# A conditioned state-space block on one core: prologue and first turn put in another order, and W1 in plain fp32 for the first chunk

## The chip, the cores and the metric

The kernel runs on one core of a Trainium2 chip. The metric is the time of one execution in device microseconds, as the median of several runs. A profile of one execution is read beside it. Inside the core there are five queues that run at the same time and wait for each other through semaphores: PE (matrix products and transposes), DVE (vector work), ACT (activations and copies), POOL (a second, slower vector engine that does not read the accumulators of PE) and SP (which only issues transfers here). Each engine works through its own list of instructions strictly in the order in which they are written, so an instruction that waits holds up everything behind it on its engine.

## The reference, cut to what matters

`x` has 128 rows of 32 steps of 128 numbers, `cond` has 128 rows of 128 numbers. The block is

```
mod  = cond @ Wm + bm                      # six tables: shift_a, scale_a, gate_a, shift_ff, scale_ff, gate_ff
u    = ln(x) * (1 + scale_a) + shift_a
a    = s5(u)                               # a linear recurrence over the 32 steps with 32 complex states, plus D * u
y    = x + gate_a * a
cond2 = cond @ Wc + bc                     # scale_c, shift_c
v    = (ln(y) * (1 + scale_c) + shift_c) * (1 + scale_ff) + shift_ff
out  = y + gate_ff * (gelu(v @ W1 + b1) @ W2 + b2)
```

`W1` is 128 x 512, `W2` is 512 x 128, and everything is in fp32. The recurrence's own coefficients (an exponential, a sine and a cosine of 32 numbers, and a table `b_bar` made from them) are computed in the kernel too.

## The kernel before, in words

The 32 steps are cut into 8 chunks of 4 steps, so a chunk is a 128 x 512 tile. The whole program is written out by hand, engine by engine; there is no scheduler, and the order of the calls in the five blocks of the code is the order in which each engine works.

The prologue (about the first 20 us) loads the tables, makes the modulation tables with PE, and computes the recurrence's coefficients in a long string of tiny DVE instructions. After it the work on a chunk `c` goes through these steps, named by the functions in the code:

- `raw1`, `mean1` (DVE) and `rstd_of(0, c)` (POOL) give the mean and the inverse deviation of `x`; `norm1` (ACT, four instructions) makes the normalised `n1`; `turn_n` (PE, four transposes) puts it by feature into the bank `p_t1`; `scale_input` (DVE) writes it, scaled, as `uT`.
- `state_inputs`, `state_carried` (PE) and `state(c, 0)`, `state(c, 1)` (DVE) run the recurrence in two pairs of steps; `state_outputs` (PE) writes the result into the bank `p_c`.
- `gate_state`, `add_state` (DVE) give `y1`, with a skip part added. For chunks 0 and 1 the skip part is multiplied into `p_c` by PE (`early_skip_shift`, `early_skip`); from chunk 2 on POOL makes it (`shift_x`, `scale_skip`, `add_skip`).
- `raw2`, `mean2` (DVE), `rstd_of(1, c)` (POOL) and, from chunk 2 on, `norm2` (ACT), `scale_w` (DVE), `shift_w` (POOL) give the second normalised input `w`. For chunks 0 and 1 DVE alone makes it (`scale_early_w`, `shift_early_w`).
- `turn_w` (PE, four transposes) turns `w` into the bank `p_t2`. `high_v` (ACT) copies it out rounded to fp32r as `v_hi`; `low_v` (DVE) writes the remainder `v_lo`.
- `hidden(f, c)` for f = 0 to 3 multiplies a quarter of `W1` with it. `W1` is split once in the same way, into `w1_hi` (ACT) and `w1_lo` (DVE, `low_w1`, four instructions), and a tile is the sum of three fp32r products: low by high, high by high, high by low. `gelu` (ACT) takes the tile to `h`, `feed_forward(f, c)` (PE, four plain fp32 products of 128 x 128) multiplies it with `W2`, and `add_ff` (DVE) makes the output, which SP stores.

The products of chunk `c` are called turn `c` below. In a turn of the loop, PE does `hidden` 0 and 1, the bias, `state_inputs(c+2)`, `feed_forward` 0, `state_carried(c+2)`, `feed_forward` 1, `state_outputs(c+2)`, `hidden` 2 and 3, `turn_w(c+1)`, `feed_forward` 2, `turn_n(c+3)`, `feed_forward` 3: it works on three chunks at once. Turn 0 is written out apart, in an order of its own, and so is what precedes it. `warm` is a product of two constant tiles into a bank that nobody reads.

## Time and profile before

| | |
|---|---|
| median of 3 runs | 117.62 us (116.52 to 118.38) |
| the profiled execution | 117.5 us, of which the span of the trace is 115.8 us |
| busy in the span | PE 101.5 us, DVE 77.7, POOL 68.0, ACT 55.5 |
| mean granted clock of PE | 0.981 of full speed |

The span runs from the first instruction to the last; 1.7 us of the execution lie outside it. Busy time of PE counts a product until its modelled end, so two products that overlap in the pipeline share time, and the distance from one start to the next tells what a product costs in a stream. An fp32 product appears in the rows as two instructions. The products of `hidden(0, c)` start turn c, so the distances between these starts show how long a turn takes.

### The profile page before, as it was taken

Reading aid. Unit: us, or ns where it says so; the run is one execution under the profiler, and the core shown is the slowest. Engines: PE = TensorE matmul, PEld = TensorE weight load, DVE = VectorE, ACT = ScalarE, POOL = GpSimd, SP = SyncE. Lnnn points to the kernel's source line nnn. Section 1 sums busy time; section 2 is a strip of 40 time slices with the busy share of each in tenths; the row PEclk is TensorE's granted clock in tenths of the full one; section 3 lists DMA queues with packets and bytes.
Section 4 is the critical chain, followed back from the end, with each engine's and each line's share of the span. In section 5 each row is a group of like instructions: output and inputs, shape, how many; then the busy total and the mean of one; then the engine's idle time right before and its main releaser. Section 6 shows DMA issues by size and latency. Waiting matters only on the chain.

```text
span 115.8 us, 2043 instructions
## 1 busy us (share of the span) xinstructions
PE 101.5 (88%) x656; PEld 88.0 (76%) x656; DVE 77.7 (67%) x304; ACT 55.5 (48%) x123; POOL 68.0 (59%) x122
## 2 busy tenths in 40 slices
PE   4998879499998994596998999999999999699970
PEld 4882567299886982584996889899998988688860
DVE  5489987970999469968766898695596478207032
ACT  0513954800366621844278629538665453663220
POOL 3848469152195754899997997999739705220000
PEclk9999999959999999999999999999999999999998
DMA  1669840000000000020020002002000200200202
GB/s 49 185 192 279 278 178 0 6 3 0 0 0 0 0 6 3 16 78 0 0 91 0 6 0 91 0 0 91 6 0 0 91 3 0 91 6 0 91 0 91
DMA packets 4660, 5.57 MB, mean 48 GB/s; under 512 B 1189, under 2 KB 2473, under 8 KB 4650
## 3 DMA queue, kind: packets, MB, share of 16 engines
q1 hardware_dynamic: 4168, 5.25, 13.7%
q10 hardware_dynamic: 290, 0.20, 0.6%
q8 instruction: 5, 0.08, 0.3%
q14 instruction: 5, 0.04, 0.1%
q0 software_dynamic: 192, 0.01, 0.1%
HBM read 3.35 MB, written 2.10 MB: 47 GB/s over the span
## 4 chain that ended last, share of the span: by engine, by line
PE 54%; DVE 19%; POOL 10%; ACT 7%; DMA 3%; issue 3%; SPq 2%; DVEq 0%; ACTq 0%; POOLq 0%
PE p_y L967 18%; PE p_c L904 5%; DVE raw_stats L429 4%; PE p_h L937 4%; PE p_h L933 4%; PE p_h L934 4%; PE p_t L833 4%; DMA x_sb<-in_x_dram 3%; PE p_y L837 3%; POOL rstd L273 3%; ACT n L752 3%; PE p_b L882 2%; PE p_b L883 2%; POOL x_shifted L288 2%; PE p_b L867 2%
## 5 line engine op out<-in xcount | busy, mean ns | idle before, releaser
L766 ACT ACTIVATE h<-p_h,b_col 128x512 f32<-128x512 f32 x32 | 21.9, 685 | 31.6 <-PE p_h L937 31.6
L967 PE MATMUL p_y<-w_sb,h 128*128 128x128 f32 x240 | 32.2, 278 | 1.6 <-ACT h L766 1.5
L967 PEld LDWEIGHTS p_y<-w_sb,h 128*128 128x128 f32 x240 | 29.1, 192 | 2.9 <-ACT h L766 2.8
L273 POOL TENSOR_TENSOR rstd<-var_eps,minus_half 128x4 f32<-128x4 f32 x16 | 16.8, 1049 | 0.2
L933 PE MATMUL p_h<-v_hi,w_lo 128*128 128x512 f32 x32 | 14.7, 458 | 0.0
L267 POOL TENSOR_SCALAR var_eps<-mean_var 128x4 f32<-128x4 f32 x16 | 3.9, 244 | 17.8 <-DVE mean_var L436 17.1
L742 ACT ACTIVATE n<-x_sb,norm_bias,rstd 128x128 f32<-128x128 f32 x32 | 13.1, 483 | 0.6 <-POOL norm_bias L278 0.6
L937 PE MATMUL p_h<-v_lo,w_hi 128*128 128x512 f32 x32 | 12.6, 395 | 0.0
L934 PE MATMUL p_h<-v_hi,w_hi 128*128 128x512 f32 x32 | 12.6, 394 | 0.0
L752 ACT ACTIVATE n<-y,norm_bias,rstd 128x128 f32<-128x128 f32 x24 | 9.8, 481 | 3.6 <-POOL norm_bias L278 3.6
L340 POOL TENSOR_TENSOR w<-w_part,shift 128x512 f32<-128x512 f32 x6 | 7.6, 1271 | 5.5 <-DVE w_part L603 5.5
L581 DVE TENSOR_TENSOR z<-p_b,shift_state 128x128 f32<-128x128 f32 x15 | 4.3, 285 | 9.2 <-PE p_b L883 7.7
L588 DVE TENSOR_TENSOR p_c<-p_c,gate_a 128x512 f32<-128x512 f32 x8 | 5.6, 698 | 6.1 <-PE p_c L904 6.1
L760 ACT CAST v_hi<-p_t 128x512 fp32r<-128x512 f32 x8 | 4.6, 581 | 8.7 <-PE p_t L833 8.7
L630 DVE TENSOR_TENSOR v_lo<-p_t,v_hi 128x512 fp32r<-128x512 f32 x8 | 5.4, 673 | 5.1 <-ACT v_hi L760 5.1
L904 PE MATMUL p_c<-cT_pair,z 128*128 128x256 f32 x32 | 8.5, 389 | 0.2 <-DVE z L581 0.2
L603 DVE TENSOR_TENSOR w_part<-n,scale 128x512 f32<-128x512 f32 x6 | 6.9, 1150 | 2.3 <-ACT n L752 2.3
L288 POOL TENSOR_TENSOR x_shifted<-x_sb,skip_shift 128x512 f32<-128x512 f32 x6 | 7.7, 1278 | 1.3 <-DVE w L621 1.3
L833 PE MATMUL p_t<-ident,n 128*128 128x128 f32 x32 | 6.5, 292 | 2.0 <-ACT n L742 1.6
L305 POOL TENSOR_TENSOR skip<-skip_part,x_shifted 128x512 f32<-128x512 f32 x6 | 7.6, 1274 | 0.9 <-POOL skip_part L296 0.5
L296 POOL TENSOR_TENSOR skip_part<-n,skip_scale 128x512 f32<-128x512 f32 x6 | 8.1, 1357 | 0.0
L882 PE MATMUL p_b<-uT,bT 128*128 128x128 f32 x30 | 6.0, 281 | 1.9 <-DVE uT L573 1.9
(216 smaller groups left out, 204.0 us busy)
## 6 DMA issues: line engine op xcount, KB each, us to landing
x_sb<-in_x_dram SPq DMA_DIRECT2D x8, 256.0 KB, 5.7
out_dram<-y SPq DMA_DIRECT2D x7, 256.0 KB, 2.0
w_sb<-in_L_cond_W_dram SPq DMA_DIRECT2D x2, 256.0 KB, 4.5
wmod<-in_L_cond_Wm_dram SPq DMA_DIRECT2D x1, 256.0 KB, 3.8
out_dram<-y SPq DMA_DIRECT2D x2, 128.0 KB, 1.8
wmod<-in_L_cond_Wm_dram ACTq DMA_DIRECT2D x1, 128.0 KB, 2.3
wmod<-in_L_cond_Wc_dram SPq DMA_DIRECT2D x1, 128.0 KB, 3.0
cond_sb<-in_cond_dram ACTq DMA_DIRECT2D x1, 64.0 KB, 1.9
```

The lines of the kernel that those rows point to most:

```text
L273: pool.tensor_tensor(rstd[k][:, c, :], var_eps[k][:, c, :], minus_half[:, :], ALU.pow) \
L288: pool.tensor_tensor(steps(x_shifted[:, s, :]), steps(x_sb[:, c, :]), over_steps(skip_shift), ALU.add) \
L742: nc.scalar.activation(n1[:, c % 4, at], x_sb[:, c, at], ACT.Identity, bias=norm_bias[0][:, c, j:j + 1], scale=rstd[0][:, c, j:j + 1]) \
L752: ins = nc.scalar.activation(n2[:, c % RING, at], y1[:, c, at], ACT.Identity, bias=norm_bias[1][:, c, j:j + 1], scale=rstd[1][:, c, j:j + 1])
L766: nc.scalar.activation(h[:, c % 2, f, :], p_h[f % 2][:, :], ACT.Gelu_apprx_tanh, bias=b1_col[:, f:f + 1]).then_inc(h_ready, 1)
L833: return pe.transpose(dst, src, ident[0:k, 0:k])
L882: pe.matmul(inputs[:, at], bT[:, :], by_pair[:, k, 0, :], start=True, stop=False)
L904: last = pe.matmul(p_c[:, 2 * k * D:2 * (k + 1) * D], z[:, c, k, :], cT_pair[:, :], start=(c >= EARLY), stop=(c >= EARLY or k == PAIRS - 1))
L933: pe.matmul(p_h[f % 2][:, :], w1_lo[:, tile], hi, start=True, stop=False)
L934: pe.matmul(p_h[f % 2][:, :], w1_hi[:, tile], hi, start=False, stop=False)
L937: pe.matmul(p_h[f % 2][:, :], w1_hi[:, tile], lo, start=False, stop=True).then_inc(w1_done, 1)
L967: ins = pe.matmul(ff_bank[:, j * D:(j + 1) * D], h[:, c % 2, f, j * NB:(j + 1) * NB], w2_sb[:, f, :], start=False, stop=(f == NF - 1 and j ...
```

## The change

- **Prologue, PE**: `early_skip(0, [0])` stood ahead of the two products for `shift_state`; it now stands behind `state_inputs(0)`. Six of the ten `warm` products ahead of chunk 1's recurrence are gone. `turn_n(2)` and `early_skip(1, ...)` move ahead of `turn_w(0)`.
- **ACT**: the three copies for the second modulation move ahead of `bT`, and `norm1(1)` ahead of the copies that wait for the last modulation product. `norm1(2)` now stands ahead of `high_v(0)` instead of behind the first two `gelu`, and `w1_hi` and `b2_hi` behind `norm1(2)`.
- **DVE**: the four instructions of `low_w1` leave the place ahead of `gate_state(0)` and become one instruction of 128 x 512 behind `state(2, 1)`. `raw1(2)` and `mean1(2)` come in their place. `scale_input(1)` and `scale_input(2)` move up, `low_v(0)` is dropped.
- **POOL**: the second modulation is cut in two, `rstd_of(0, 2)` moves ahead of `rstd_of(1, 0)`, and the skip parts of chunks 2 and 3 (`shift_x`, `scale_skip`, `add_skip`) move ahead of `rstd_of(1, 1)` and `rstd_of(1, 2)`. In the loop `shift_x` stands ahead of `rstd_of(0, ...)` instead of behind it.
- **Chunk 0's hidden tiles**: `high_v(0)` writes an unrounded copy `v_first`, and `hidden(f, 0)` is one plain fp32 product of `W1` as loaded with it. From chunk 1 on the three fp32r products stay.
- **Turn 0, PE**: `state_inputs(2)` moves from behind `hidden(3, 0)` to behind `hidden(1, 0)`, and `state_carried(2)`, `turn_w(1)` and `state_outputs(2)` follow it up.

```diff
             carry_matrices()
+            second_scale()
             rstd_of(0, 1)
-            second_modulation()
+            second_shift()
+            rstd_of(0, 2)
             rstd_of(1, 0)
             pool.wait_ge(w_ready, 1)
             skip_tables()
-            rstd_of(0, 2)
-            rstd_of(0, 3)
-            rstd_of(1, 1)
-            pool.wait_ge(w_ready, 2)
             shift_x(2)
             scale_skip(2)
             add_skip(2)
+            rstd_of(1, 1)
+            rstd_of(0, 3)
+            pool.wait_ge(w_ready, 2)
+            shift_x(3)
+            scale_skip(3)
+            add_skip(3)
             rstd_of(1, 2)
             rstd_of(0, 4)
-            shift_x(3)
...
             state(0, 0)
+            raw_stats_of(0, 2, [0, 1])
             state(0, 1)
-            for f in range(NF):
-                low_w1(f)
+            raw_stats_of(0, 2, [2, 3])
+            mean1(2)
             gate_state(0)
...
+            scale_input(1)
             scale_early_w(0)
-            scale_input(1)
             shift_early_w(0)
             state(1, 0)
-            raw1(2)
+            scale_input(2)
             state(1, 1)
-            low_v(0)
-            mean1(2)
...
             def hidden(f, c):
...
+                if c == 0:
+                    pe.matmul(p_h[f % 2][:, :], w1_sb[:, tile], v_first[:, :], start=True, stop=True) \
+                      .then_inc(w1_done, 1)
+                    return
                 pe.matmul(p_h[f % 2][:, :], w1_lo[:, tile], hi, start=True, stop=False)
                 pe.matmul(p_h[f % 2][:, :], w1_hi[:, tile], hi, start=False, stop=False)
...
             turn_n(1)
+            early_skip_shift(1)
             warm(p_y[0], 4)
-            early_skip_shift(1)
-            warm(p_y[0], 6)
             state_inputs(1)
+            turn_n(2)
+            early_skip(1, range(STEPS))
             turn_w(0)
             state_carried(1)
-            early_skip(1, range(STEPS))
 
             hidden(0, 0)
             state_outputs(1)
             hidden(1, 0)
+            state_inputs(2)
             ff_bias(0)
             feed_forward(0, 0)
-            feed_forward(1, 0)
-            turn_n(2)
+            state_carried(2)
             hidden(2, 0)
             hidden(3, 0)
-            state_inputs(2)
+            feed_forward(1, 0)
+            turn_w(1)
             feed_forward(2, 0)
-            state_carried(2)
-            turn_w(1)
+            state_outputs(2)
             feed_forward(3, 0)
-            state_outputs(2)
             turn_n(3)
```

Three places of the new order are shown as rows of the program, before and after. The first is PE from `turn_n(1)` (the transposes of `n`) to the last instruction ahead of `hidden(0, 0)`; L837 before and L841 after are the `warm` products, L915 and L921 `early_skip_shift(1)`, L919 and L925 `early_skip(1)`. Before:

```order
L833 MATMUL p_t<-ident,n 128x128 x4
L837 MATMUL p_y<-ident 128x128 x4
L915 MATMUL p_c<-d_diag,shift1T 128x128 x4
L837 MATMUL p_y<-ident 128x128 x6
L882 MATMUL p_b<-uT,bT 128x128
L883 MATMUL p_b<-uT,bT_odd 128x128
L867 MATMUL p_b<-z,carry 128x128
```

Behind these rows stand the second pair of `state_inputs(1)`, `turn_w(0)`, `state_carried(1)` and `early_skip(1)`. After, at the same place:

```order
L837 MATMUL p_t<-ident,n 128x128 x4
L921 MATMUL p_c<-d_diag,shift1T 128x128 x4
L841 MATMUL p_y<-ident 128x128 x4
L888 MATMUL p_b<-uT,bT 128x128
L889 MATMUL p_b<-uT,bT_odd 128x128
L873 MATMUL p_b<-z,carry 128x128
```

Behind these stand the second pair of `state_inputs(1)`, then `turn_n(2)`, `early_skip(1)`, `turn_w(0)` and `state_carried(1)`. Six `warm` products have gone, and the transposes of chunk 2 and the skip products of chunk 1 now precede the transposes of `w`.

The second place is ACT from the copy of `b1_col` (`b_col`) to `high_v(0)`, whose row is the last one. Before:

```order
L795 COPY b_col<-p_y 128x4
L797 ACTIVATE scale_ff<-p_h 128x128
L798 ACTIVATE scale_c<-p_h 128x128
L799 COPY shift_c<-p_h 128x128
L801 CAST w_hi<-w_sb 128x512
L802 COPY gate_ff<-p_h 128x128
L804 COPY shift<-p_y 128x128
L805 ACTIVATE scale<-p_y 128x128
L807 CAST b_hi<-b_rows 1x128
L808 CAST b_hi<-b_rows 1x128
L742 ACTIVATE n<-x_sb,norm_bias,rstd 128x128 x4
L760 CAST v_hi<-p_t 128x512
```

After:

```order
L803 COPY b_col<-p_y 128x4
L804 COPY gate_ff<-p_h 128x128
L745 ACTIVATE n<-x_sb,norm_bias,rstd 128x128 x4
L807 COPY shift<-p_y 128x128
L808 ACTIVATE scale<-p_y 128x128
L745 ACTIVATE n<-x_sb,norm_bias,rstd 128x128 x4
L811 CAST w_hi<-w_sb 128x512
L813 CAST b_hi<-b_rows 1x128
L814 CAST b_hi<-b_rows 1x128
L764 COPY v_first<-p_t 128x512
```

`norm1(1)` (the first group of four) no longer stands behind the two copies that wait for the last modulation product, and `norm1(2)` (the second group) has come ahead of `high_v(0)`.

The third place is DVE from `state(0, 0)` to `shift_early_w(0)`, which makes the first `w`. Before:

```order
L581 TENSOR_TENSOR z<-p_t,shift_state 128x128
L581 TENSOR_TENSOR z<-p_b,shift_state 128x128
L557 TENSOR_TENSOR w_lo<-w_sb,w_hi 128x128 x4
L588 TENSOR_TENSOR p_c<-p_c,gate_a 128x512
L596 TENSOR_TENSOR y<-p_c,x_sb 128x512
L429 BN_STATS raw_stats<-y 128x6 x4
L436 BN_AGGR mean_var<-raw_stats 128x2 x4
L612 SCALAR_TENSOR_TENSOR w_part<-y,mean_var,scale 128x128 x4
L573 TENSOR_TENSOR uT<-p_t,scale1T 128x512
L621 SCALAR_TENSOR_TENSOR w<-w_part,rstd,shift 128x128 x4
```

After:

```order
L585 TENSOR_TENSOR z<-p_t,shift_state 128x128
L435 BN_STATS raw_stats<-x_sb 128x6 x2
L585 TENSOR_TENSOR z<-p_b,shift_state 128x128
L435 BN_STATS raw_stats<-x_sb 128x6 x2
L442 BN_AGGR mean_var<-raw_stats 128x2 x4
L592 TENSOR_TENSOR p_c<-p_c,gate_a 128x512
L600 TENSOR_TENSOR y<-p_c,x_sb 128x512
L435 BN_STATS raw_stats<-y 128x6 x4
L442 BN_AGGR mean_var<-raw_stats 128x2 x4
L577 TENSOR_TENSOR uT<-p_t,scale1T 128x512
L616 SCALAR_TENSOR_TENSOR w_part<-y,mean_var,scale 128x128 x4
L625 SCALAR_TENSOR_TENSOR w<-w_part,rstd,shift 128x128 x4
```

The split of `W1` has left this place, chunk 2's statistics have come into it, and `scale_input(1)` (`uT`) stands ahead of the scaling of `w` instead of between its two halves.

## Rows read from the trace of the kernel before

**Rows 1.** The page: busy us, share of the span and instructions of each engine.

```profile
PE 101.5 (88%) x656; PEld 88.0 (76%) x656; DVE 77.7 (67%) x304; ACT 55.5 (48%) x123; POOL 68.0 (59%) x122
```

**Rows 2.** Windows, all engines: stretch, busy time by engine, PE's granted clock, DMA.

```profile
23.00:24.00 1.00, 1.00 (x5) 1.00 (x6) 1.00 (x4) 0.00 (x0) 1.00 (x1) 0.50 0.00 0
```

**Rows 3.** Timeline of PE, 18 to 31 us: start, duration, instruction, idle before.

```profile
18.22 1.13 PE L904 MATMUL p_c<-cT_pair,z 128*128 128x256 f32 x4
19.62 0.59 PE L842 MATMUL p_y<-rows,ones 128*128 128x256 f32 x2
21.84 1.54 PE L833 MATMUL p_t<-ident,n 128*128 128x128 f32 x4 [1.62 <-ACT n L742]
23.17 1.91 PE L837 MATMUL p_y<-ident 128*128 128x128 f32 x8
24.87 1.67 PE L915 MATMUL p_c<-d_diag,shift1T 128*128 128x128 f32 x8
26.38 1.50 PE L837 MATMUL p_y<-ident 128*128 128x128 f32 x12
28.84 0.60 PE L833 MATMUL p_t<-ident,w 128*128 128x128 f32 x4
30.52 0.48 PE L933 MATMUL p_h<-v_hi,w_lo 128*128 128x512 f32 x1
```

**Rows 4.** Timeline of ACT, 21 to 30 us.

```profile
21.20 1.65 ACT L742 ACTIVATE n<-x_sb,norm_bias,rstd 128x128 f32<-128x128 f32 x4
29.47 0.59 ACT L760 CAST v_hi<-p_t 128x512 fp32r<-128x512 f32 x1 [6.63 <-PE p_t L833]
```

**Rows 5.** Timeline of POOL, 16 to 24 us.

```profile
16.69 0.23 POOL L267 TENSOR_SCALAR var_eps<-mean_var 128x4 f32<-128x4 f32 x1 [0.46 <-DVE mean_var L436]
18.32 0.20 POOL L278 TENSOR_TENSOR norm_bias<-neg_mean,rstd 128x4 f32<-128x4 f32 x1
19.58 0.58 POOL L334 TENSOR_TENSOR shift<-shift_ff,shift2a 128x128 f32<-128x128 f32 x1
22.91 1.21 POOL L273 TENSOR_TENSOR rstd<-var_eps,minus_half 128x4 f32<-128x4 f32 x1
```

**Rows 6.** Timeline of DVE, 18 to 26 us.

```profile
18.43 1.42 DVE L557 TENSOR_TENSOR w_lo<-w_sb,w_hi 128x128 fp32r<-128x128 f32 x4 [0.27 <-ACT w_hi L801]
19.77 0.69 DVE L588 TENSOR_TENSOR p_c<-p_c,gate_a 128x512 f32<-128x512 f32 x1
23.67 0.68 DVE L573 TENSOR_TENSOR uT<-p_t,scale1T 128x512 f32<-128x512 f32 x1
24.27 1.13 DVE L621 SCALAR_TENSOR_TENSOR w<-w_part,rstd,shift 128x128 f32<-128x128 f32 x4
```

**Rows 7.** The chain that ended last, three pieces: start, duration, what.

```profile
67.11 0.89 PE p_y L967 x8
68.00 0.23 PE p_h L933
...
77.73 0.23 PE p_h L933
```

**Rows 8.** Timeline of PE: starts of turns 1, 2 and 3, and a wait in turn 1.

```profile
42.26 0.47 PE L933 MATMUL p_h<-v_hi,w_lo 128*128 128x512 f32 x1
54.39 0.66 PE L833 MATMUL p_t<-ident,w 128*128 128x128 f32 x4 [1.06 <-POOL w L340]
57.03 0.48 PE L933 MATMUL p_h<-v_hi,w_lo 128*128 128x512 f32 x1
67.76 0.48 PE L933 MATMUL p_h<-v_hi,w_lo 128*128 128x512 f32 x1
```

**Rows 9.** Turn 1 on ACT and POOL, timelines: norm2(2) and shift_w(2).

```profile
46.86 1.65 ACT L752 ACTIVATE n<-y,norm_bias,rstd 128x128 f32<-128x128 f32 x4 [2.93 <-POOL norm_bias L278]
53.06 1.28 POOL L340 TENSOR_TENSOR w<-w_part,shift 128x512 f32<-128x512 f32 x1
```

**Rows 10.** Line 603 (scale_w): count, shortest/median/longest ns, first and last start.

```profile
L603 DVE TENSOR_TENSOR w_part<-n,scale x6: 694/1178/1473, 49.1 to 99.8; 128x512 f32<-128x512 f32 x6
```

More of the change, by code:

```diff
@@ L135, in conditioned_s5_block @@
         w = sb("w", [NB, RING, CW])
+        v_first = sb("v_first", [D, CW])
         v_hi = sb("v_hi", [D, RING, CW], F32R)
@@ L386, in _ @@
             add_skip(2)
+            rstd_of(1, 1)
[4 more added lines that the diff above has]
+            add_skip(3)
             rstd_of(1, 2)
             rstd_of(0, 4)
-            shift_x(3)
             for i in range(1, NC):
-                if i + 2 < NC:
+                if i >= 2 and i + 2 < NC:
                     scale_skip(i + 2)
@@ L395, in _ @@
                     shift_w(i + 1)
+                if i + 3 < NC:
+                    shift_x(i + 3)
                 if i + 4 < NC:
                     rstd_of(0, i + 4)
-                if i + 3 < NC:
-                    shift_x(i + 3)
                 if i + 2 < NC:
@@ L552, in _, with low_w1 @@
                                      ALU.mult, ALU.subtract).then_inc(b_bar_ready, 1)
-            def low_w1(f):
-                tile = slice(f * D, (f + 1) * D)
-                if f == 0:
-                    dve.wait_ge(w1_hi_ready, 1)
-                dve.tensor_tensor(w1_lo[:, tile], w1_sb[:, tile], w1_hi[:, tile].bitcast(F32), ALU.subtract) \
+            def low_w1():
+                dve.wait_ge(w1_hi_ready, 1)
+                dve.tensor_tensor(w1_lo[:, :], w1_sb[:, :], w1_hi[:, :].bitcast(F32), ALU.subtract) \
                    .then_inc(w1_split, 1)
@@ L691, in _ @@
             mean2(1)
+            state(2, 0)
             scale_early_w(1)
-            scale_input(2)
             shift_early_w(1)
-            state(2, 0)
             state(2, 1)
+            low_w1()
             low_v(1)
@@ L759, in high_v @@
                     act.wait_ge(w1_done, NF * (c - RING + 1))
-                nc.scalar.copy(v_hi[:, c % RING, :], p_t2[:, :]).then_inc(v_hi_ready, 1)
+                into = v_first[:, :] if c == 0 else v_hi[:, c % RING, :]
+                nc.scalar.copy(into, p_t2[:, :]).then_inc(v_hi_ready, 1)
             def gelu(f, c):
@@ L799, in _ @@
             nc.scalar.copy(shift_c[:, :], p_h[1][:, 3 * D:4 * D]).then_inc(ff_tables_ready, 1)
-            act.wait_ge(w1_landed, 16)
-            nc.scalar.copy(w1_hi[:, :], w1_sb[:, :]).then_inc(w1_hi_ready, 1)
+            act.wait_ge(bT_in_psum, 1)
+            nc.scalar.copy(bT_odd[:, 1, :], p_t2[:, even]).then_inc(bT_ready, 1)
+            nc.scalar.copy(bT[:, :], p_t2[:, 0:2 * R]).then_inc(bT_ready, 1)
+            act.wait_ge(shift_state_in_psum, 1)
+            nc.scalar.copy(shift_state[:, :], p_h[0][:, 0:NB]).then_inc(shift_state_ready, 1)
+            act.wait_ge(cT_zeroed, 1)
+            act.wait_ge(cT_in_psum, 1)
+            nc.scalar.activation(cT_pair[even, 0:D], p_y[0][even, 0:D], ACT.Identity, scale=c_sign[even, :])
+            nc.scalar.activation(cT_pair[odd, D:2 * D], p_y[0][odd, 0:D], ACT.Identity, scale=c_sign[odd, :])
+            nc.scalar.copy(b1_col[:, :], p_y[0][:, D:D + NF]).then_inc(cT_ready, 1)
             nc.scalar.copy(gate_ff[:, :], p_h[1][:, D:2 * D]).then_inc(gate_ff_ready, 1)
+            norm1(1)
             act.wait_ge(mod_a_in_psum, 1)
@@ L805, in _ @@
             nc.scalar.activation(scale1[:, :], p_y[1][:, D:2 * D], ACT.Identity, bias=1.0).then_inc(skip_parts_ready, 1)
+            norm1(2)
+            act.wait_ge(w1_landed, 16)
+            nc.scalar.copy(w1_hi[:, :], w1_sb[:, :]).then_inc(w1_hi_ready, 1)
             act.wait_ge(b2_landed, 32)
@@ L808, in _ @@
             nc.scalar.copy(b2_hi[32:33, :], b2_rows[32:33, :]).then_inc(b2_hi_ready, 1)
-            norm1(1)
             high_v(0)
@@ L812, in _ @@
             gelu(1, 0)
-            norm1(2)
             gelu(2, 0)
             gelu(3, 0)
+            high_v(1)
             norm1(3)
-            high_v(1)
             for i in range(1, NC):
@@ L1007, in _ @@
             last.then_inc(bT_in_psum, 1)
-            pe.wait_ge(uT_ready, 1)
-            early_skip(0, [0])
             pe.wait_ge(bT_ready, 2)
@@ L1015, in _ @@
             state_inputs(0)
-            early_skip(0, [1])
+            early_skip(0, [0])
             state_carried(0)
-            early_skip(0, [2, 3])
+            early_skip(0, [1, 2, 3])
             state_outputs(0)
```

23 lines of the change are left out of this document (9 added, 14 removed).

## The prediction, made before the changed kernel was timed

> **What bounds the kernel now.** I read the page first, then PE's timeline, then the chain of waits, then the other engines' timelines at each place where PE waits. The page says that PE is busy for 88% of the span and no other engine for more than 67% [rows 1], so the time is PE's work plus PE's waits. The chain shows where PE is full: from turn 3 on it runs from product to product, and one turn costs 77.73 - 68.00 = 9.7 us [rows 7]. Turns 1 and 2 are longer: turn 1 starts at 42.26, turn 2 at 57.03, turn 3 at 67.76, so they take 14.8 and 10.7 us [rows 8]. That is 6.1 us of waiting above two full turns. And turn 0 starts only at 30.52, though the first chunk's recurrence was through PE when `state_outputs(0)` ended at 18.22 + 1.13 = 19.35 [rows 3]. The change works on these two stretches alone, so I follow the starts of turns 0, 1, 2 and 3 and leave what comes after turn 3 as it is.
>
> **Before turn 0: 30.52 becomes 26.4.** Three strands meet here.
>
> DVE. `gate_state(0)` starts at 19.77, not at 19.35, because the four pieces of `low_w1` occupy 18.43 to 19.85 [rows 6]. They leave. Chunk 2's statistics, which take their place, go into gaps around `state(0, 1)` and I let them end before 19. Moving `early_skip(0, [0])` (one fp32 product, 0.22) behind the first recurrence product brings that chain forward by 0.2, so `gate_state(0)` starts at about 19.15, 0.6 earlier. `scale_input(1)` started 3.9 us after `gate_state(0)` with `scale_early_w(0)` (about 1.06) between [rows 6]; without it, it starts 2.84 after, at 22.0, and `uT` is there at 22.65 instead of 24.35. `scale_early_w(0)` then ends at 23.75. The power that the second half needs ended at 22.91 + 1.21 = 24.12 [rows 5] and comes 0.6 earlier too, at 23.5. So `w` of chunk 0 ends at 24.9, against 24.27 + 1.13 = 25.4 [rows 6].
>
> POOL and ACT. `rstd_of(0, 1)` ran from 16.69 to 18.52 [rows 5], 1.83 us, yet `norm1(1)` started at 21.20 [rows 4], behind copies that wait for the last modulation product (ended at 20.21 [rows 3]). After the change one table product stands ahead of `rstd_of(0, 1)`; its inputs are ready early, so it costs 0.1 at most, and `norm1(1)` runs from 18.7 to 20.35. Then POOL has the other two table products (1.1, the last ended 20.16, 1.6 after `rstd_of(0, 1)` with all three between [rows 5]) and `rstd_of(0, 2)`, 1.83, until 21.6, and `norm1(2)` ends at 23.25. Behind it on ACT, ahead of `high_v(0)`, stand `w1_hi` and `b2_hi`. I give them 1.3 and they end at 24.6, before they could hold up `high_v(0)` at 25.8. `rstd_of(1, 0)` behind them on POOL waits for its statistics at 21.9 anyway.
>
> PE. The modulation product ends near 20.0, the fourth piece of `n1` comes at 20.35, and `turn_n(1)` ends at 20.75. Before, PE waited 1.62 us for `n1` and then took 1.3 us for four transposes that came one by one [rows 3]. Then follow `early_skip_shift(1)` and four `warm`, four fp32 products each, 0.89 per four at full clock [rows 7]: 22.5. Before, the same eight products ran at the half clock: the granted clock was 0.50, the lower of its two levels, from 23 to 24 us [rows 2], and they took 24.87 - 23.17 = 1.7 and 26.38 - 24.87 = 1.5 [rows 3], 1.4 us more than at full clock; the six further `warm` that go are another 1.3. I assume full clock now, since PE has no hole comparable to the one that began at 20.2. `state_inputs(1)` starts with `uT` at 22.7 and takes five products, 1.1; `turn_n(2)` 0.44; `early_skip(1)` 0.89; so `turn_w(0)` starts at 25.15, 0.2 after `w` is ready and 3.7 before its old start at 28.84 [rows 3]. The copy `v_first` starts at 25.8 instead of 29.47 and takes 0.59 [rows 4]. `hidden(0, 0)` starts at 26.4: **4.1 us gained**.
>
> **Turn 0: 11.74 becomes about 11.6.** A plain fp32 tile of 128 x 512 has no row. Its nearest rows are the fp32 products of 128 x 128, four in 0.89 us, and the fp32r part of 128 x 512, 0.23 [rows 7]. Four times the columns of the first give 0.89; the low bound is the three parts that it replaces, 0.69. I take 0.89, since type and columns agree: four tiles cost 0.8 us more. The bound is worth 0.8 the other way. `turn_n(2)` (0.44) has moved out, and two waits shrink: `uT` of chunk 2 is written before turn 0, and nothing waits for `low_v(0)`. I set the turn at 11.6, which puts turn 1 at 38.0: 0.15 more gained. Plain fp32 as such gains nothing here: the split of `W1` ended at 19.85 and was never waited for; its use is the DVE time above.
> DVE must also deliver: `w` of chunk 1 at 33.9, `turn_w(1)` starting at 34.3. Then comes `low_w1` as one instruction. Its nearest rows are line 603, also two fp32 tiles of 128 x 512 from SBUF: 0.69 at the shortest, 1.47 at the longest [rows 10]; four pieces took 1.42. Even 1.47 ends at 35.5, when the rounded copy for `low_v(1)` arrives. It is hidden either way; if that cover went it would cost up to 0.8.
>
> **Turn 1: 14.8 becomes 12.45.** The longest waits before were for chunk 3's `uT` and states, and 1.06 for `w` of chunk 2 [rows 8]. In the new turn 0 `state_outputs(2)` comes one `feed_forward` (0.89) earlier, and DVE's string behind it too. I place `uT` at 40.4 (PE is ready at 39.6), the first state of chunk 3 at 43.9 (PE at 42.5), the second at 45.4 behind `scale_w(2)`, whose `n2` comes at 43.35 instead of 46.86 + 1.65 = 48.5 [rows 9]. These are waits of 0.8, 1.4 and 0.4, 2.6 in all. The fourth wait goes: `shift_w(2)` ran at 53.06 [rows 9] behind three skip instructions of POOL, which now run in turn 0 and at the start of turn 1. From `state_outputs(3)` on there are 5 us of work, so turn 2 starts at 50.45: **2.3 gained**.
>
> **Turn 2: 10.7 becomes 9.95**, a full turn and 0.2 of a wait: POOL has its skip work behind it, where before it was late for `norm2(3)`. **0.8 gained.** From turn 3 on nothing is gained: PE is full there already. The order of `shift_x` and `rstd_of(0, ...)` in POOL's loop changes nothing as long as PE is full.
>
> **The sum.** 4.1 + 0.15 + 2.3 + 0.8 = 7.35 us. The profiled execution is 117.5, of which 115.8 is the span; 117.5 - 7.35 = 110.15. The median shown is 0.1 above that execution, so I predict **110.2 us**.
>
> **The rule on shared ports.** Line 603 takes 0.69 to 1.47 us for the same shape [rows 10]; its first instruction, in turn 1, ran beside POOL's skip work and is among the long ones.
> The Trainium skill, in GPSIMD Engine Reference, Key points, says that POOL shares its SBUF interfaces with the vector engine and contends with instructions that have two SBUF inputs. By that rule the trace agrees, and `scale_w(2)` would now be short.
> In the sum I kept 1.47 for it. If it takes 0.69, the third wait above (0.4) vanishes, and the time is 109.8. I give this a part of the forecast's chance, as below.
>
> **Rivals.**
> - *The clock falls again.* PE still meets short holes at 20.4, 22.5 and 25.8, with transposes around them. For it: before, the clock fell after a hole of 1.6 us and four spaced transposes. Against: no such hole is left. Price: the 1.4 us of before, at the same kind of work: 111.6. Chance 0.12.
> - *The waits of turns 1 and 2 stay.* POOL now stands in `scale_skip(3)` until `norm1(3)` is done, which on ACT comes behind `high_v(1)`, and `rstd_of(1, 2)`, `norm2(2)` and `scale_w(2)` queue behind it. I have POOL idle there for 1.5 us and still in time. If each of these comes 2 to 3 us later than I place it, only 4.25 is kept: 113.4. Chance 0.15.
> - *Slower than before: the half clock stays.* The six `warm` that go were the last of the ten, and it is around them that the clock came back. Without them PE could stay at half clock through the sparser turn 0. From `early_skip_shift(1)` to turn 1 PE has some 15 us of work; each us of it at half clock costs another. It decides at 7.4 us of such work, twice and more what ran slow before (eight products and what lies beside them); through all of it, less 1 us of waits, the time is 110.2 + 14 = 124. Against: PE gets denser, not sparser. Chance 0.03.
> - *109.8 by the shared ports*: chance 0.15. My own sum: 0.55.
>
> **Numbers.** These cases lie between 109.8 and 113.4, but for the slow one. The fp32 tile's low bound takes 0.8 off the sum, and I allow 0.2 to 0.5 for waits placed by hand: 108.8 to 113.6. Faster by over 2% (which is about what a measurement of this kernel can tell from no change) means below 115.3. All cases but the last are there, except that of the 0.27 of the first two rivals I put 0.05 on both coming together: 110.2 + 1.4 + 3.2 = 114.8, and a little more of either passes 115.3. So faster 0.92, same 0.05, slower 0.03.
>
> **What would show it.** Right: PE's clock at 1.00 throughout 20 to 27 us; `hidden(0, 0)` near 26.4 and the first fp32r `hidden` of chunk 1 near 38; line 603's successor short at its first instruction or not; the distance from turn 1 to turn 2 near 12.5 and no wait for POOL's `w` in it; turn 3 onwards 9.7 each. Wrong: half-clock products before turn 0, `turn_w(0)` waiting behind `turn_n(2)` for `norm1(2)`, or a long wait for chunk 3's states in turn 1.

## The result, and the profile after

The changed kernel takes **109.98 us** in the median of four executions (109.95 to 110.67), beside 117.07 us of four of the kernel before on the same chip (116.52 to 118.38): a ratio of 0.942, with a 95% interval of 0.935 to 0.950. I had forecast 110.2, in a range of 108.8 to 113.6. The profiled execution took 109.95, with a span of 108.2; before it was 117.5 with a span of 115.8.

Each turn is found by the first product of its `hidden(0, i)` in PE's timeline:

| | before | forecast | after | gained by then |
|---|---|---|---|---|
| turn 0 starts | 30.52 | 26.4 | 26.36 | 4.16 |
| turn 1 starts | 42.26 | 38.0 | 38.29 | 3.97 |
| turn 2 starts | 57.03 | 50.45 | 50.46 | 6.57 |
| turn 3 starts | 67.76 | 60.4 | 60.18 | 7.58 |
| from there to the end of the span | 48.04 | the same | 48.02 | 7.6 |

The page, which answers to [rows 1]. PE's busy time fell by 3.7 us, the span by 7.6, so the rest is time in which PE no longer waits; PE's share rose from 88% to 90%:

```profile
PE 97.8 (90%) x640; PEld 84.8 (78%) x640; DVE 75.2 (70%) x300; ACT 55.3 (51%) x123; POOL 67.6 (62%) x122
```

PE's clock in the stretch of [rows 2], by the windows; it was 0.50 and is 1.00:

```profile
23.00:24.00 1.00, 1.00 (x12) 1.00 (x11) 0.96 (x5) 0.94 (x3) 0.35 (x1) 1.00 0.00 0
```

PE's timeline, which answers to [rows 3] and [rows 8] (start, duration, instruction, idle before):

```profile
19.82 0.65 PE L837 MATMUL p_t<-ident,n 128*128 128x128 f32 x4
20.64 1.16 PE L921 MATMUL p_c<-d_diag,shift1T 128*128 128x128 f32 x8 [0.17 <-DVE y L600]
21.64 1.06 PE L841 MATMUL p_y<-ident 128*128 128x128 f32 x8
22.54 0.49 PE L888 MATMUL p_b<-uT,bT 128*128 128x128 f32 x2
...
25.09 0.60 PE L837 MATMUL p_t<-ident,w 128*128 128x128 f32 x4
...
26.36 1.13 PE L942 MATMUL p_h<-v_first,w_sb 128*128 128x512 f32 x2 [0.45 <-ACT v_first L764]
...
31.91 0.49 PE L873 MATMUL p_b<-z,carry 128*128 128x128 f32 x2 [0.47 <-DVE z L585]
...
38.29 0.47 PE L945 MATMUL p_h<-v_hi,w_lo 128*128 128x512 f32 x1
...
40.69 0.49 PE L888 MATMUL p_b<-uT,bT 128*128 128x128 f32 x2 [0.53 <-DVE uT L577]
...
44.16 0.49 PE L873 MATMUL p_b<-z,carry 128*128 128x128 f32 x2 [1.20 <-DVE z L585]
...
47.88 0.60 PE L837 MATMUL p_t<-ident,w 128*128 128x128 f32 x4
...
50.46 0.48 PE L945 MATMUL p_h<-v_hi,w_lo 128*128 128x512 f32 x1
...
60.18 0.48 PE L945 MATMUL p_h<-v_hi,w_lo 128*128 128x512 f32 x1
```

The reader is to see three things. The 1.62 us of waiting for `n1` is gone: the four transposes stand directly behind the modulation products, at 19.82. `early_skip_shift(1)` and the four `warm` (four fp32 products each, of which a row counts every one twice) run at full clock, 1.0 and 0.9 from one start to the next, where they had taken 1.7 and 1.5. And turn 1 has two waits left, 0.53 and 1.20, none of them for POOL's `w`.

ACT's timeline, beside [rows 4] and [rows 9]: `norm1(1)` at 18.44 instead of 21.20, the copy of `v` at 25.72 instead of 29.47, `norm2(2)` at 42.36 instead of 46.86:

```profile
18.44 1.65 ACT L745 ACTIVATE n<-x_sb,norm_bias,rstd 128x128 f32<-128x128 f32 x4 [1.03 <-POOL norm_bias L279]
...
25.72 0.59 ACT L764 COPY v_first<-p_t 128x512 f32<-128x512 f32 x1 [1.77 <-PE p_t L837]
...
42.36 1.65 ACT L755 ACTIVATE n<-y,norm_bias,rstd 128x128 f32<-128x128 f32 x4 [2.40 <-POOL norm_bias L279]
```

DVE's timeline, beside [rows 6] and [rows 10]: `gate_state(0)` at 19.16, `scale_input(1)`, which ends at 22.49, the second instruction of `split_b2` at 27.64, `gate_state(1)` behind it, `low_w1` in one piece, and `scale_w(2)`:

```profile
19.16 0.70 DVE L592 TENSOR_TENSOR p_c<-p_c,gate_a 128x512 f32<-128x512 f32 x1 [0.44 <-PE p_c L910]
...
21.83 0.66 DVE L577 TENSOR_TENSOR uT<-p_t,scale1T 128x512 f32<-128x512 f32 x1
...
27.64 1.26 DVE L568 TENSOR_TENSOR b_split<-b_rows,b_hi 1x128 fp32r<-1x128 f32 x1
28.94 0.70 DVE L592 TENSOR_TENSOR p_c<-p_c,gate_a 128x512 f32<-128x512 f32 x1
29.67 0.69 DVE L600 TENSOR_TENSOR y<-p_c,x_sb 128x512 f32<-128x512 f32 x1
...
34.63 0.68 DVE L561 TENSOR_TENSOR w_lo<-w_sb,w_hi 128x512 fp32r<-128x512 f32 x1
...
44.04 0.73 DVE L607 TENSOR_TENSOR w_part<-n,scale 128x512 f32<-128x512 f32 x1
```

POOL's timeline: the skip work of chunk 2 now stands beside turn 0, and `shift_w(2)` comes at 44.85, waiting for DVE, where [rows 9] had it at 53.06 behind POOL's own work:

```profile
27.48 1.28 POOL L297 TENSOR_TENSOR skip_part<-n,skip_scale 128x512 f32<-128x512 f32 x1
28.91 1.27 POOL L306 TENSOR_TENSOR skip<-skip_part,x_shifted 128x512 f32<-128x512 f32 x1
...
44.85 1.27 POOL L343 TENSOR_TENSOR w<-w_part,shift 128x512 f32<-128x512 f32 x1 [0.62 <-DVE w_part L607]
```

### The profile page after: what moved, and what is told of

Its sections match the earlier page's. It is cut to its first block, busy times and chain, and to the rows that moved or that the text cites. A ratio compares the mean times of both kernels' runs of the same rounds, so it can differ in the third digit from the quotient of the medians.

```text
span 108.2 us, 2008 instructions
## 1 busy us (share of the span) xinstructions
PE 97.8 (90%) x640; PEld 84.8 (78%) x640; DVE 75.2 (70%) x300; ACT 55.3 (51%) x123; POOL 67.6 (62%) x122
## 4 chain that ended last, share of the span: by engine, by line
PE 66%; DVE 21%; ACT 3%; DMA 3%; issue 2%; SPq 2%; DVEq 0%; ACTq 0%
PE p_y L979 23%; PE p_c L910 6%; PE p_t L837 6%; PE p_h L945 5%; PE p_h L949 5%; PE p_h L946 5%; DVE raw_stats L435 5%; PE p_b L873 3%; DMA x_sb<-in_x_dram 3%; PE p_b L888 2%; PE p_b L889 2%; DVE p_c L592 2%; DVE y L600 2%; SPq L216 2%; PE p_c L925 2%
## 5 line engine op out<-in xcount | busy, mean ns | idle before, releaser
L945 PE MATMUL p_h<-v_hi,w_lo 128*128 128x512 f32 x28 | 12.7, 455 | 0.0
L949 PE MATMUL p_h<-v_lo,w_hi 128*128 128x512 f32 x28 | 11.0, 394 | 0.0
L946 PE MATMUL p_h<-v_hi,w_hi 128*128 128x512 f32 x28 | 11.0, 394 | 0.0
L634 DVE TENSOR_TENSOR v_lo<-p_t,v_hi 128x512 fp32r<-128x512 f32 x7 | 4.7, 667 | 4.5 <-ACT v_hi L764 4.5
L873 PE MATMUL p_b<-z,carry 128*128 128x128 f32 x30 | 6.1, 284 | 1.7 <-DVE z L585 1.7
L435 DVE BATCH_NORM_STATS2 raw_stats<-x_sb 128x6 f32<-128x128 f32 x32 | 7.3, 278 | 0.1
L435 DVE BATCH_NORM_STATS2 raw_stats<-y 128x6 f32<-128x128 f32 x32 | 7.0, 281 | 0.3
```

Of the source, the lines that this page charges most:

```text
L435: ins = dve.bn_stats(raw_stats[k][:, c, j, :], src[:, c, j * D:(j + 1) * D])
L873: return pe.matmul(p_b[:, k * NB:(k + 1) * NB], carry[:, :, :].rearrange("r k p -> r (k p)"), before, start=False, stop=True)
L945: pe.matmul(p_h[f % 2][:, :], w1_lo[:, tile], hi, start=True, stop=False)
L946: pe.matmul(p_h[f % 2][:, :], w1_hi[:, tile], hi, start=False, stop=False)
L949: pe.matmul(p_h[f % 2][:, :], w1_hi[:, tile], lo, start=False, stop=True).then_inc(w1_done, 1)
```

## The experiments

Theory: `n1` in time is the larger half of the gain before turn 0, POOL's skip work that of turns 1 and 2, and plain fp32 is worth almost nothing. Rivals: the gain before turn 0 comes from the clock or from the `warm` products that left; or from the work that plain fp32 takes off DVE.

**How they are compared.** Two things vary from one execution to the next of the same program. The first product on `b_bar` starts anywhere from 14.05 to 14.91 us, and all that follows moves with it: in three traces of one course, the changed kernel's two and the one without its four `warm`, it starts at 14.11, 14.33 and 14.80, and the time less that start is 95.84, 95.85 and 95.86. So in the traces I count from there. And PE's clock falls to 0.50 for a while in some executions. The table gives the distance of the start of turn 0, and of the bias products (`ff_bias`) of turns 1, 2 and 3, from that first product.

| kernel | turn 0 | bias 1 | bias 2 | bias 3 | clock in the early part |
|---|---|---|---|---|---|
| before | 16.25 | 29.46 | 44.24 | 54.97 | 0.50 near 23 to 26 |
| before, eight more warm | 14.72 | 27.95 | 42.70 | 53.41 | full |
| before, fp32 part alone | 14.73 | 27.95 | 42.65 | 53.37 | full |
| before, norm1(1) earlier alone | 14.18 | 27.39 | 42.17 | 52.88 | 0.50 near 16 to 19 |
| after | 12.25 | 25.66 | 37.82 | 47.55 | full |
| after, a second time | 12.24 | 25.64 | 37.82 | 47.54 | full |
| after, norm1 late again | 14.29 | 27.22 | 39.38 | 49.10 | full |
| after, four warm out | 12.25 | 25.66 | 37.84 | 47.56 | full |
| after, fp32r parts in chunk 0 | 12.36 | 25.82 | 38.02 | 47.76 | full |
| after, POOL's skip work late again | 13.77 | 27.17 | 41.10 | 51.84 | 0.50 near 16 to 19 |
| after, split_b2 earlier | 12.25 | 25.11 | 37.29 | 47.02 | full |
| after, turn 1 reordered | 12.25 | 25.66 | 37.33 | 47.05 | full |
| after, both of these | 12.25 | 25.10 | 36.77 | 46.50 | full |

**One move done alone: `norm1(1)` earlier.** From the kernel before, on ACT:

```diff
             nc.scalar.copy(gate_ff[:, :], p_h[1][:, D:2 * D]).then_inc(gate_ff_ready, 1)
+            norm1(1)
             act.wait_ge(mod_a_in_psum, 1)
...
-            norm1(1)
             high_v(0)
```

> The kernel before with one move alone: norm1(1) on ACT ahead of the copies that wait for the last modulation product. My theory (PE's late start of turn 0 came mostly from norm1(1) standing behind those copies, with the fall of the clock as its consequence): PE's clock stays at 1.00 from 20 to 27 us, turn 0 starts at 27.0 instead of 30.5 (uT of chunk 1 is ready only at 24.35, which now ends last), and the time is 114.1. Rival that the clock falls all the same, since ten warm products and four spaced transposes are what PE has there: 115.5. Rival that the gain of the whole change is the plain fp32 first chunk: 117.5.

Measured: 114.9 us (114.25 to 115.41, four), ratio 0.980 (0.971 to 0.988), between the 114.1 of my theory and the 115.5 of the rival. In the profiled execution the clock fell, but not where it had fallen before. The windows show it at 0.50 from 16 to 18 us, and full from 22 to 24:

```profile
16.00:18.00 2.00, 2.00 (x11) 2.00 (x11) 0.71 (x6) 1.10 (x6) 1.46 (x4) 0.50 0.11 41
...
22.00:24.00 2.00, 2.00 (x21) 2.00 (x20) 1.83 (x11) 0.63 (x3) 0.23 (x1) 1.00 0.00 0
```

By then `state_outputs(0)` is 1.5 us later than in the kernel before (5.47 after the first product on `b_bar`, beside 3.95), and still turn 0 starts 2.1 earlier than before. With the hole gone, PE keeps its clock at 20 to 26. Behind all ten `warm` it still waits 0.26 for `uT` of chunk 1, so in this order they hold nothing up:

```profile
25.50 0.49 PE L882 MATMUL p_b<-uT,bT 128*128 128x128 f32 x2 [0.26 <-DVE uT L573]
```

**Plain fp32 alone.** From the kernel before: chunk 0 multiplied in plain fp32, `low_w1` as one piece in turn 0, `low_v(0)` gone; the order of everything else kept.

```diff
-            for f in range(NF):
-                low_w1(f)
             gate_state(0)
...
-            low_v(0)
...
             state(2, 1)
+            low_w1()
...
+                if c == 0:
+                    pe.matmul(p_h[f % 2][:, :], w1_sb[:, tile], v_first[:, :], start=True, stop=True)
```

> The kernel before with the other part alone: chunk 0's hidden tiles in plain fp32, low_w1 as one instruction behind state(2, 1), low_v(0) dropped, no other move. My theory: gate_state(0) starts 0.4 earlier, but turn 0 still starts near 30.5, because PE is held by n1 of chunk 1 and then by the half clock; the four tiles cost 0.8 us more: 118 (117.5 to 118.3). Rival that the fp32 part carries the gain through DVE's freed 1.4 us: turn 0 starts 1 to 1.4 us earlier and the time is 116.1 to 116.5, or less.

Measured: 117.06 us (116.53 to 118.46, ten), ratio 0.999 (0.993 to 1.004): nothing gained or lost. The profiled execution kept its clock, and shows the kernel before as it is without the fall. PE's timeline:

```profile
22.36 1.39 PE L831 MATMUL p_t<-ident,n 128*128 128x128 f32 x4 [1.62 <-ACT n L739]
23.59 1.06 PE L835 MATMUL p_y<-ident 128*128 128x128 f32 x8
...
25.38 1.50 PE L835 MATMUL p_y<-ident 128*128 128x128 f32 x12
26.72 0.39 PE L882 MATMUL p_b<-uT,bT 128*128 128x128 f32 x2
```

The same hole of 1.62 us, and no half clock behind it. From `turn_n(1)` on PE does not wait until turn 0 starts at 29.60, though DVE has `uT` of chunk 1 ready at 24.51:

```profile
23.83 0.68 DVE L572 TENSOR_TENSOR uT<-p_t,scale1T 128x512 f32<-128x512 f32 x1
```

So here, other than with `norm1(1)` early, the six `warm` at 25.38 stand in the way of `state_inputs(1)`. The DVE time that `low_w1` gives back brings nothing, since `n1` is late. The 0.8 us that I expected four fp32 tiles to add does not show either: from turn 0 to the bias product of turn 1 it takes 13.22, as before (13.21).

**Plain fp32 undone.** From the changed kernel: the rounded `W1`, `low_w1` and `low_v(0)` back ahead of their first use, chunk 0 in three parts.

```diff
             mean1(2)
+            low_w1()
             gate_state(0)
...
+            low_v(0)
             raw1(3)
...
-                if c == 0:
-                    pe.matmul(p_h[f % 2][:, :], w1_sb[:, tile], v_first[:, :], start=True, stop=True) \
-                      .then_inc(w1_done, 1)
-                    return
```

> The changed kernel with chunk 0 back in three fp32r products, w1_hi on ACT ahead of norm1(1), low_w1 (one instruction) on DVE ahead of gate_state(0), low_v(0) behind state(1, 1); every other move stays. My theory (plain fp32 costs PE 0.7 us and saves DVE the split and low_v): the three parts give PE 0.7 back and cost DVE 0.25 to 0.9 ahead of gate_state(0) and 0.7 in turn 0: 110.6 (110.0 to 111.4). Rival that the fp32 first chunk is where the gain comes from: 113 or more.

Measured: 110.42 us (110.29 to 110.87, four), ratio 0.942 (0.934 to 0.951); in the table 0.11 later at turn 0 and 0.21 at turn 3. `low_w1` in one piece takes 0.72 on DVE and sets `gate_state(0)` to 19.56. Counted from the first product on `b_bar`, which starts at 14.39 here and at 14.11 in the changed kernel, that is 0.12 later:

```profile
18.92 0.72 DVE L561 TENSOR_TENSOR w_lo<-w_sb,w_hi 128x512 fp32r<-128x512 f32 x1
19.56 0.68 DVE L592 TENSOR_TENSOR p_c<-p_c,gate_a 128x512 f32<-128x512 f32 x1
```

This trace shows one thing more, in `split_b2`: its first instruction, a copy with one input that takes 0.18 in the kernel before, lasts 0.73 and ends with POOL's `scale_skip(2)`, and the subtraction behind it takes its 0.28:

```profile
28.53 0.73 DVE L567 CAST b_split<-b_hi 1x128 fp32r<-1x128 f32 x1
29.29 0.28 DVE L568 TENSOR_TENSOR b_split<-b_rows,b_hi 1x128 fp32r<-1x128 f32 x1
...
27.91 1.28 POOL L297 TENSOR_TENSOR skip_part<-n,skip_scale 128x512 f32<-128x512 f32 x1
```

**`norm1(1)` and `norm1(2)` late again.** From the changed kernel, on ACT:

```diff
-            norm1(1)
             act.wait_ge(mod_a_in_psum, 1)
...
-            norm1(2)
-            act.wait_ge(w1_landed, 16)
-            nc.scalar.copy(w1_hi[:, :], w1_sb[:, :]).then_inc(w1_hi_ready, 1)
...
             nc.scalar.copy(b2_hi[32:33, :], b2_rows[32:33, :]).then_inc(b2_hi_ready, 1)
+            norm1(1)
+            norm1(2)
+            act.wait_ge(w1_landed, 16)
+            nc.scalar.copy(w1_hi[:, :], w1_sb[:, :]).then_inc(w1_hi_ready, 1)
             high_v(0)
```

> The changed kernel with norm1(1) on ACT back behind the modulation copies and the rounding of b2, norm1(2) and w1_hi behind it; nothing else changes. My theory: norm1(1) runs from about 21.1 to 22.8 instead of 18.4 to 20.1, and everything on PE from turn_n(1) on is 2.1 to 2.4 us later. By this delay alone the time is 112.1; if PE's clock falls to half as it did before the change (PE again has a hole from 20 us on), the same products cost about 1.4 us more: 113.5. The granted clock of 20 to 28 us tells the two apart.

Measured: 113.28 us (112.29 to 113.88, four), ratio 0.964 (0.957 to 0.970). The execution of 112.29 kept its clock (mean 0.999), the other three did not (0.983 to 0.985, 113.3 and more); so the two answers that the expectation set against each other both occur. In the one without the fall turn 0 is 2.04 later, and PE waits for `n1` first:

```profile
22.46 1.40 PE L837 MATMUL p_t<-ident,n 128*128 128x128 f32 x4 [1.77 <-ACT n L745]
```

That is the hole again. By the bias product of turn 1 1.56 of it is left: PE no longer waits in turn 0, where the changed kernel waits 0.47 for a state of chunk 2. The starts of the other three executions are not on record, so their distance from the 112.29 is not the price of a fall.

**The four `warm` out.** From the changed kernel:

```diff
             early_skip_shift(1)
-            warm(p_y[0], 4)
             state_inputs(1)
```

> The changed kernel without its four warm products ahead of state_inputs(1). They fill 0.9 us in which PE waits for uT of chunk 1 (ready at 22.5). If the clock holds without them: 110.0, turn 0 still starts at 26.4. If the clock falls because of the hole of 0.9 us (the rival in which the warm products keep it up): products at 0.50 ahead of turn 0, turn 0 starts at about 27.8, 111.4.

Measured: 110.66 us (110.25 to 110.67, four), ratio 0.941 (0.935 to 0.947). The clock is full (0.999 and above as the mean of every execution), and all distances are those of the changed kernel. PE merely waits where it had warmed:

```profile
23.23 0.49 PE L888 MATMUL p_b<-uT,bT 128*128 128x128 f32 x2 [0.74 <-DVE uT L577]
```

**POOL's skip work late again.** From the changed kernel:

```diff
             pool.wait_ge(w_ready, 2)
-            shift_x(3)
-            scale_skip(3)
-            add_skip(3)
             rstd_of(1, 2)
             rstd_of(0, 4)
+            shift_x(3)
             for i in range(1, NC):
-                if i >= 2 and i + 2 < NC:
+                if i + 2 < NC:
```

> The changed kernel with POOL's skip part of chunk 3 (shift_x, scale_skip, add_skip) put back behind rstd_of(1, 2) and rstd_of(0, 4), as it was; nothing else changes. My theory: shift_w(2) waits for them on POOL again, PE waits about 1.2 us for w of chunk 2 in turn 1, and norm2(3) comes late in turn 2: turn 1 is 13.4 us or more instead of 12.2, turn 2 about 11 instead of 9.7, the time 112.4 (111.5 to 113.2). Rival that turns 1 and 2 got shorter only because turn 0 started earlier: 110.0.

Measured: 113.85 us (113.03 to 114.41, four), ratio 0.970 (0.961 to 0.980); its execution at full clock is the one of 113.03, inside the range that I had given, the median above it. From bias product to bias product turn 1 becomes 1.77 longer and turn 2 1.01, 2.8 us together. PE's timeline of it has the wait for POOL's `w` again, one of 0.44 for the second state of chunk 3, and one in turn 2:

```profile
47.57 1.13 PE L908 MATMUL p_c<-cT_pair,z 128*128 128x256 f32 x4 [0.44 <-DVE z L583]
...
51.16 0.66 PE L835 MATMUL p_t<-ident,w 128*128 128x128 f32 x4 [1.07 <-POOL w L343]
...
58.47 1.16 PE L977 MATMUL p_y<-w_sb,h 128*128 128x128 f32 x8 [0.56 <-ACT h L768]
```

POOL's timeline says why `w` is late there. `shift_w(2)` stands behind two instructions of the skip of chunk 3:

```profile
46.72 1.72 POOL L297 TENSOR_TENSOR skip_part<-n,skip_scale 128x512 f32<-128x512 f32 x1
48.58 1.30 POOL L306 TENSOR_TENSOR skip<-skip_part,x_shifted 128x512 f32<-128x512 f32 x1
49.84 1.27 POOL L343 TENSOR_TENSOR w<-w_part,shift 128x512 f32<-128x512 f32 x1
```

And DVE's says why the second state is: `scale_w(2)` runs ahead of it, beside POOL's skip work, and takes 1.70 where the changed kernel has 0.73:

```profile
45.61 1.70 DVE L605 TENSOR_TENSOR w_part<-n,scale 128x512 f32<-128x512 f32 x1
```

**The hole filled.** From the kernel before, eight more `warm` where PE waits for `n1`:

```diff
             modulation(p_y[1][:, 0:2 * D], 0, 2 * D, bm_landed).then_inc(mod_a_in_psum, 1)
+            warm(p_y[0], 8)
             turn_n(1)
```

> The kernel before with eight more warm products ahead of turn_n(1), in the hole of PE that began at 20.2 us and in which it waits for norm1(1); nothing else changes. If the half clock that followed the hole cost before's profiled execution 1.0 to 1.5 us, and comes from the hole: the clock stays at 1.00 from 20 to 28 us in every execution, turn 0 starts at about 29.0 instead of 30.5, the time is 116.1 to 116.5 in every execution and the executions of 117.5 are gone. If the hole has no part in it: executions at both 116.5 and 117.5 as before, median 117.5.

Measured: 116.48 us (116.02 to 117.56, ten), ratio 0.994 (0.990 to 0.999). Nine of the ten executions kept a mean clock of 0.995 or more, not all as I had expected; the tenth had 0.980 and took 117.56. Of the 41 executions of the kernel before that stand beside these experiments, 29 had 0.985 or less, and those took 117.4 to 117.8 or 118.1 to 118.6 us where the other twelve took 116.5 to 116.6. Where in them the clock fell, the means do not tell. With the hole filled PE is never idle there:

```profile
20.13 1.95 PE L837 MATMUL p_y<-ident 128*128 128x128 f32 x16
21.92 1.39 PE L833 MATMUL p_t<-ident,n 128*128 128x128 f32 x4
```

Turn 0 starts at 14.72 after the first product on `b_bar`, as in the fp32 kernel that met the hole and kept its clock. So the fall cost the profiled execution of before 1.5 us, and filling the hole saves only that. The eight stand ahead of `turn_n(1)`; what the ten behind it cost, this run does not test.

**`split_b2` earlier.** In the changed kernel its subtraction, of one row of 128 elements, took 1.26 us and held up `gate_state(1)`.

```diff
             scale_input(2)
+            split_b2()
             state(1, 1)
...
             mean1(3)
-            split_b2()
             gate_state(1)
```

> The changed kernel with the split of b2 on DVE moved from ahead of gate_state(1), where its subtraction took 1.26 us beside POOL's skip work instead of 0.28, into DVE's idle time ahead of state(1, 1). If this stretched instruction is what made turn 0 11.9 instead of 11.6: gate_state(1) starts 0.5 us earlier, PE's wait of 0.47 for the first state of chunk 2 shrinks to about 0, the time is 109.6 (-0.4). If the subtraction is stretched there as well (POOL is making the skip tables): 109.8 to 110.2, and state(1, 1) is late.

Measured: 110.1 us (109.34 to 110.73, six), ratio 0.937 (0.932 to 0.941). The medians do not show a gain, the distances do: in the trace the bias product of turn 1 comes 0.55 earlier. DVE's timeline: the subtraction now runs ahead of POOL's long instructions, and `gate_state(1)` waits for its input, not for the row:

```profile
25.82 0.45 DVE L568 TENSOR_TENSOR b_split<-b_rows,b_hi 1x128 fp32r<-1x128 f32 x1
...
28.33 0.70 DVE L592 TENSOR_TENSOR p_c<-p_c,gate_a 128x512 f32<-128x512 f32 x1 [0.55 <-PE p_c L910]
```

**Turn 1 reordered.** The first state of chunk 3 ahead of `raw1(5)` on DVE, and `gelu(1, 1)` ahead of `norm2(2)` on ACT, in turn 1 alone.

```diff
                 add_ff(i - 1)
+                if i == 1:
+                    state(i + 2, 0)
                 if i + 4 < NC:
                     raw1(i + 4)
...
                 gelu(0, i)
+                if i == 1:
+                    gelu(1, i)
                 if i + 1 < NC:
                     norm2(i + 1)
```

> The changed kernel with two moves in turn 1 alone: gelu(1, 1) on ACT ahead of norm2(2), and state(3, 0) on DVE ahead of raw1(5). If what is left of turn 1's waits (0.53, 1.20 and the wait for gelu) hangs on these two places: state_carried(3) 0.8 earlier, state_outputs(3) 1.0 to 1.3 earlier, turn 1 about 11 us instead of 12.2, the time 108.9 (108.6 to 109.4). Rival: POOL's chain behind n1 of chunk 3 (scale_skip(3) to rstd_of(1, 2), norm2(2), scale_w(2), shift_w(2)) ends last anyway, PE then waits at turn_w(2): 109.6 to 110.

Measured: 110.15 us (109.69 to 111.22, six), ratio 0.939 (0.934 to 0.945). In the trace turn 1 is 0.49 shorter, of the 1.2 that I expected, and the time is above the 108.6 to 109.4 that I gave. The rival had PE wait at `turn_w(2)`; no such wait shows. The wait for the first state shrinks from 1.20 to 0.43, but one of 0.25 for the second state appears:

```profile
43.63 0.49 PE L878 MATMUL p_b<-z,carry 128*128 128x128 f32 x2 [0.43 <-DVE z L585]
...
45.27 1.13 PE L915 MATMUL p_c<-cT_pair,z 128*128 128x256 f32 x4 [0.25 <-DVE z L585]
```

**The changed kernel once more, and both improvements together,** on one chip. The second kernel holds the two diffs just shown.

> The changed kernel once more, beside the next one: 110.0 (109.9 to 110.7, by when the small tables of the prologue land).

> The changed kernel with both improvements: split_b2 ahead of state(1, 1), and in turn 1 gelu(1, 1) ahead of norm2(2) and state(3, 0) ahead of raw1(5). Each took 0.5 us off the distance from the tables' transposes to turn 3. If they add up: 1.0 less than the changed kernel, 109.0. If DVE's string behind state_outputs(2) takes one of them back: 109.4.

Measured: 110.39 us (110.01 to 110.64, six), ratio 0.943 (0.938 to 0.949), for the changed kernel; 109.58 us (109.05 to 110.24, six), ratio 0.937 (0.931 to 0.943), for both. In the traces the two savings add up: 0.53 and 0.50 alone, 1.05 together. The executions differ by 0.8 in the median, and it is the fastest kernel here.

## Why the prediction was right

**The place of the gain.** It was read from PE's waits ahead of turn 3, and it lies there: 7.58 us by the start of turn 3, 0.02 more in the 48 us behind.

**Before turn 0, 4.1 forecast and 4.16 measured.** 0.16 of it is the start of the first product on `b_bar`, 14.27 before and 14.11 after, which varies by itself. The other 4.00 (16.25 to 12.25) can be followed along PE. The half clock is 1.5 of it (16.25 to 14.73), near the 1.4 that I had named, but not every execution of the kernel before pays it. The other 2.48 is read against the trace of fp32 alone, at full clock. The products behind `turn_n(1)` start 2.19 earlier; the six `warm` that left are 1.34; the products that moved ahead of `turn_w(0)` cost 1.43, which the prediction had as 0.44 and 0.89; and behind `turn_w(0)` 0.49 comes back. The eight products between take 0.11 more. So the parts that the working named are there.

They do not stand by themselves. What the `warm` cost depends on when `uT` of chunk 1 comes. With `norm1(1)` late PE runs from `turn_n(1)` to turn 0 without a wait, and all ten are in its way; with `norm1(1)` early and DVE's old order they are cover, and PE waits 0.26 behind them. No run took the six out alone. In the changed kernel `uT` ends at 22.49 and PE takes it at 22.54, so the last four cost nothing (12.25 with and without them); six more would delay PE by about 1.3, an estimate from these rows. The largest single strand is `norm1(1)` on ACT: late again, it costs 2.04 of the 2.48.

The times need the same care. The kernel before takes 116.5 us where its clock holds, and against that the change seems to gain 6.5. But the execution of 116.53 with fp32 alone starts its first product on `b_bar` at 14.87, the changed kernel's of 109.95 at 14.11. Counted from there to the bias product of turn 3, the change saves 7.4 us against the profiled execution and 5.8 (53.37 to 47.55) against one at full clock.

**Turn 0, 11.6 forecast and 11.93 measured.** The size of the fp32 tile was right: 0.86 each, as the chain shows it (it joins two tiles, every product counted twice), for an estimate of 0.89.

```profile
32.40 1.72 PE p_h L942 x4
```

The step that failed is "DVE must also deliver": it followed `w` of chunk 1 and `low_w1`, and left `split_b2` at its old 0.28 us. POOL's skip work now runs beside it, and the subtraction lasts as long as POOL's instruction: to 28.90, where POOL's ends at 28.76. `gate_state(1)` then comes 0.55 late, and PE waits 0.47 for a state of chunk 2. Moved away it is 0.45 us long, and 0.55 comes back. `low_w1` was hidden, at 0.68.

**Turn 1, 12.45 forecast and 12.17 measured.** The waits for `uT` and for the first state are there, 0.53 and 1.20 for 0.8 and 1.4. The third, 0.4, is not: `scale_w(2)` took 0.73, for the 1.47 that I kept. That is what the rival at 109.8 said, and with POOL's skip work back beside it the instruction took 1.70 and the wait came, 0.44.
The rule that I had weighed in the prediction says so. The Trainium skill, in GPSIMD Engine Reference, Key points, has POOL share its SBUF interfaces with the vector engine and contend with instructions that have two SBUF inputs. The trace agrees on both sides: `scale_w(2)` without a wide POOL instruction beside it takes 0.73, `split_b2` with two such inputs and POOL beside it 1.26, and `add_state(1)` at 29.67, which has one input in PSUM, 0.69 beside POOL's `add_skip`. I applied the rule to the instruction that it frees and not to the one that it newly hits. Two inputs are not the whole of it here: the copy in `split_b2` has one, and it lasted 0.18 in the kernel before, where POOL ran a 128x4 instruction beside it, but 0.26 in the changed kernel and 0.73 with the parts put back, both times until 0.07 after the end of a 128x512 one. The same sentence of the page also names instructions in a 2-port perf mode; whether this copy is one, no run here shows.

The wait for POOL's `w` is gone, as forecast, and putting POOL's skip work back restores it. That work explains 1.77 of the 2.62 by which turn 1 is shorter from bias product to bias product, and all of turn 2's 1.00. The remaining 0.85 shows at chunk 3's `uT`. PE waited 1.61 for it before, but 0.53 in the changed kernel, and 0.53 with POOL's skip work late as well:

```profile
45.74 0.49 PE L882 MATMUL p_b<-uT,bT 128*128 128x128 f32 x2 [1.61 <-DVE uT L573]
```

I had put this wait down to the earlier `state_outputs(2)`; the moves that bring it about were not tried one by one. Two of them are missing from the list of the change: `state(2, 0)` on DVE now stands ahead of `scale_early_w(1)`, and `high_v(1)` on ACT ahead of `norm1(3)`.

**Turn 2, 9.95 forecast and 9.72 measured.** I had left 0.2 for a wait, and there is none.

**How near the sum came is in part luck.** Turn 0 was 0.33 longer than forecast and turns 1 and 2 were 0.28 and 0.23 shorter, so the misses offset each other. Those of turns 0 and 1 come from the same rule, weighed at one place and not at the other.

**The rivals.** The clock did not fall in any execution of the changed kernel (none of ten), so that one and the slower one did not happen; the kernel without its four `warm` kept the clock as well, so the changed kernel did not owe it to them. It is not proof against a fall: with POOL's skip work late two of four executions had a mean of 0.980, and with turn 1 reordered one of six had 0.978 and took 111.22 us. POOL is early for `shift_w(2)` and waits for DVE there (0.62), against the rival that has it late.
